# A Mamba-2 layer with an MoE head on 8 cores: x, the dt weights and the head's weights laid out by partition

### What is the reference?

```python
def reference(hidden_states, ...):
    # --- layer 0 (seq_postln) ---
    x = hidden_states                     # (8, 2048, 4096) float32
    x = _layernorm(x + mamba(x, in_proj_w, ..., out_proj_w), axis=-1)
    x = _layernorm(x + ffn(x, W_up, gate_w, expert_bias, lora_A, lora_B), axis=-1)
    return x

# mamba: H = 64 heads, P = 64, N = 128, G = 8, K = 4, I = 4096
proj = jnp.einsum('bld,pd->blp', hidden_states, in_proj_w)
gate = proj[..., :I]
hbc = proj[..., I:I + CONV_DIM]
dt = proj[..., -H:]
...
xBC = jax.nn.silu(conv)                   # causal convolution of 4 taps over hbc
...
dt_p = jax.nn.softplus(dt + dt_bias)
dA = jnp.exp(dt_p * A)
def step(state, inp):
    dA_t, dtx_t, B_t, C_t = inp
    state = state * dA_t[..., None, None] + dtx_t[..., None] * B_t[:, :, None, :]
    y_t = jnp.einsum('bhpn,bhn->bhp', state, C_t)
    return (state, y_t)
...
yn = (yg * lax.rsqrt(var + EPS)).reshape(B, L, I) * norm_weight
yn = yn * jax.nn.silu(gate)
out = jnp.einsum('bli,di->bld', yn, out_proj_w)

# ffn: E = 4 experts, R = 8
logits = x_flat @ gate_w.T + expert_bias
one_hot = jax.nn.one_hot(jnp.argmax(logits, axis=-1), E, dtype=x_flat.dtype)
base_out = jnp.einsum('bth,oh->bto', x, W_up)
z = jnp.einsum('nh,erh->ner', x_flat, lora_A)
d = jnp.einsum('ner,ehr->neh', z, lora_B) * SCALE
delta = jnp.einsum('neh,ne->nh', d, one_hot)
return base_out + delta.reshape(B, T, H)
```

### Which lines change?

The host lays x out as (stretch, quarter of the features, partition, 8 feature tiles, 512 times), so that one DMA brings a quarter of a stretch, 128 partitions with one row of 16 KB each, where eight DMAs with rows of 2 KB did. 128 DMAs for x become 16, still in the order of the stretches; the semaphore of a quarter counts one DMA. The dt weights come as one row of 8 KB for each partition, where each partition read 32 pieces of 256 B. The head's gate and LoRA weights come as one array with its zeros already in it, one row of 8 KB for each partition, where two DMAs read pieces of 16 B and 128 B into a tile that was cleared before. The residual's loads of x in the second stage read the new layout: rows of 2 KB as before, 16 KB apart where they were 8 KB apart.

```diff
--- before.py
+++ after.py
@@ -78,8 +78,9 @@
     def dint(name, r, c, dt):
         return nc.dram_tensor(name, [r, c], dt, kind="Internal").ap().tensor
 
-    xt = din("xt", DM, L)
-    win_t = din("win_t", 81 * 128, DM)
+    xt = din("xt", NT * 4 * 128, 8 * TT)
+    win_t = din("win_t", 80 * 128, DM)
+    wdt_in = din("wdt_in", 128, 32 * 64)
     wout_t = din("wout_t", 32 * 128, DM)
     wup_t = din("wup_t", 32 * 128, DM)
     cw_in = din("cw_in", 128, 192)
@@ -88,9 +89,8 @@
     alog = din("alog", 1, 64)
     dvec = din("dvec", 1, 64)
     nw_in = din("nw_in", 128, 32)
-    gwT = din("gwT", DM, 4)
+    ag_in = din("ag_in", 128, 32 * 64)
     ebias = din("ebias", 1, 4)
-    loraA_T = din("loraA_T", DM, 32)
     loraB_st = din("loraB_st", 32, DM)
     cst_in = din("cst_in", 128, 512)
     hbc_sp = dint("hbc_sp", CONV, HP, BF16)
@@ -106,6 +106,10 @@
 
     def rows(t, w, r0, nr, c0, ncol):
         return bass.AP(t, r0 * w + c0, [[w, nr], [1, ncol]])
+
+    def xrows(tt, dc):
+
+        return bass.AP(xt, ((tt * 4 + dc // 8) * 128 * 8 + dc % 8) * TT, [[8 * TT, 128], [1, TT]])
 
     ar32 = stack.enter_context(nc.sbuf_tensor("AR", [128, ARENA_F32], F32))
     ar16 = ar32.bitcast(BF16)
@@ -302,7 +306,7 @@
     VS = Steps(sem("v_st"), "mean sq var")
     AS = Steps(sem("a_st"), "ln rstd")
     a_stp = sem("a_stp")
-    v_sub, g_h, v_h, a_h, g_ag = sem("v_sub"), sem("g_h"), sem("v_h"), sem("a_h"), sem("g_ag")
+    v_sub, g_h, v_h, a_h = sem("v_sub"), sem("g_h"), sem("v_h"), sem("a_h")
     PH = Steps(sem("p_head"), "z lgT ohT sel")
     VH = Steps(sem("v_head"), "lg zb lgt max oh ohT zm")
 
@@ -589,7 +593,8 @@
             if mat == 1:
                 j = tt * 32 + oc
                 e.wait_ge(d_lo[j % 4], 16 * (j // 4 + 1))
-            e.dma_start(xs[G % 3], rows((xt, h1f_sp)[mat], L, oc * 128, 128, tt * TT, TT)).then_inc(d_xs[G % 3], 16)
+            src = xrows(tt, oc) if mat == 0 else rows(h1f_sp, L, oc * 128, 128, tt * TT, TT)
+            e.dma_start(xs[G % 3], src).then_inc(d_xs[G % 3], 16)
 
         def load_ln(j):
             k, tt, ic = job(j)
@@ -649,7 +654,7 @@
                 m, r = n
                 i, it = order[m]
                 if i == 0:
-                    e.wait_ge(d_x[it][r], 16 * 8)
+                    e.wait_ge(d_x[it][r], 16)
                 if r == 0:
                     if it == 0:
                         e.wait_ge(*w_sem(i))
@@ -762,7 +767,7 @@
             if G in head_at:
                 t = head_at[G]
                 e.wait_ge(a_h, 32 * (t + 1))
-                e.wait_ge(d_ag, 32)
+                e.wait_ge(d_ag, 16)
                 e.wait_ge(d_bst, 16)
                 for dc in range(32):
                     mm = e.matmul(PSG[0:64, 0:TT], ag[:, dc * 64:(dc + 1) * 64], ysl(t, dc),
@@ -1169,13 +1174,13 @@
                 e.dma_start(gbuf(tt * 32 + ic), rows(gate_sp, L, ic * 128, 128, tt * TT, TT)).then_inc(
                     d_gg[tt][ic // 8], 16)
 
-        e.dma_start(bfap(O_T[0], [[64, 32], [1, 64]]),
-                    bass.AP(win_t, 80 * 128 * DM, [[DM, 128], [128, 32], [1, 64]])).then_inc(d_wdt, 16)
+        e.dma_start(wdt, rows(wdt_in, 2048, 0, 128, 0, 2048)).then_inc(d_wdt, 16)
         for i in range(3):
             load_tile(i)
         for it in range(NT):
-            for dc in range(32):
-                e.dma_start(xsl(it, dc), rows(xt, L, dc * 128, 128, it * TT, TT)).then_inc(d_x[it][dc // 8], 16)
+            for q in range(4):
+                e.dma_start(bfv(O_BIG + it * 32768 + q * 8192, 8 * TT),
+                            rows(xt, 8 * TT, (it * 4 + q) * 128, 128, 0, 8 * TT)).then_inc(d_x[it][q], 16)
             if it == 0:
                 e.memset(zero, 0.0).then_inc(g_cst, 1)
                 e.memset(epsc, 1e-5).then_inc(g_cst, 1)
@@ -1248,14 +1253,9 @@
         load_gates(1)
         for s in range(4):
             e.wait_ge(d_ev[s], 16 * ev_count(s, NM - 1))
-        e.memset(ag, 0.0).then_inc(g_ag, 1)
         e.wait_ge(v_gt, 32)
         e.dma_start(bstT, rows(loraB_st, DM, 0, 32, 0, DM)).then_inc(d_bst, 16)
-        e.wait_ge(g_ag, 1)
-        e.dma_start(bfap(O_AG, [[64, 32], [1, 4]]),
-                    bass.AP(gwT, 0, [[4, 128], [128 * 4, 32], [1, 4]])).then_inc(d_ag, 16)
-        e.dma_start(bfap(O_AG + 64, [[64, 32], [1, 32]]),
-                    bass.AP(loraA_T, 0, [[32, 128], [128 * 32, 32], [1, 32]])).then_inc(d_ag, 16)
+        e.dma_start(ag, rows(ag_in, 2048, 0, 128, 0, 2048)).then_inc(d_ag, 16)
         for G, (mat, oc, tt) in enumerate(group):
             e.wait_ge(a_sq, G + 1)
             if G > 0:
@@ -1299,6 +1299,16 @@
     return np.ascontiguousarray(r.reshape(ntile * 128, 4096))
 
 
+def tile_k(w):
+    n = w.shape[1]
+    return np.ascontiguousarray(w.reshape(32, 128, n).transpose(1, 0, 2).reshape(128, 32 * n))
+
+
+def tile_x(x):
+    r = x.reshape(-1, 512, 4, 8, 128).transpose(0, 2, 4, 3, 1)
+    return np.ascontiguousarray(r.reshape(-1, 8 * 512))
+
+
 def make_consts():
     consts = np.zeros((128, 512), np.float32)
     ii, jj = np.arange(128)[:, None], np.arange(128)[None, :]
@@ -1320,7 +1330,8 @@
     consts = make_consts()
 
     common = dict(
-        win_t=tile_w(a["L0_attn_in_proj_w"].T, 81),
+        win_t=tile_w(a["L0_attn_in_proj_w"][:80 * 128].T, 80),
+        wdt_in=tile_k(a["L0_attn_in_proj_w"][80 * 128:].T),
         wout_t=tile_w(a["L0_attn_out_proj_w"].T, 32),
         wup_t=tile_w(a["L0_ffn_W_up"].T, 32),
         cw_in=np.ascontiguousarray(cw.reshape(48, 128, 4).transpose(1, 0, 2).reshape(128, 192)),
@@ -1329,14 +1340,14 @@
         alog=a["L0_attn_A_log"].reshape(1, 64),
         dvec=a["L0_attn_D"].reshape(1, 64),
         nw_in=np.ascontiguousarray(a["L0_attn_norm_weight"].reshape(32, 128).T),
-        gwT=np.ascontiguousarray(a["L0_ffn_gate_w"].T),
+        ag_in=tile_k(np.concatenate([a["L0_ffn_gate_w"].T, np.zeros((DM, 28), np.float32),
+                                     a["L0_ffn_lora_A"].reshape(32, DM).T], axis=1)),
         ebias=a["L0_ffn_expert_bias"].reshape(1, 4),
-        loraA_T=np.ascontiguousarray(a["L0_ffn_lora_A"].reshape(32, DM).T),
         loraB_st=np.ascontiguousarray(a["L0_ffn_lora_B"].transpose(0, 2, 1).reshape(32, DM)),
         cst_in=consts,
     )
     nc = build_mamba(L)
-    in_maps = [dict(common, xt=np.ascontiguousarray(x[b].T)) for b in range(B)]
+    in_maps = [dict(common, xt=tile_x(x[b])) for b in range(B)]
     res = run_bass_kernel_spmd(nc, in_maps, core_ids=list(range(B)))
     out = np.stack([np.ascontiguousarray(res.results[b]["out_fm"]).T for b in range(B)])
     return np.ascontiguousarray(out, dtype=np.float32)
```

### Where does the old version spend its time?

The page is one execution under the profiler, slowest core; times in us unless marked ns, Lnnn a source line. Parts: engine busy times, 40 slices in busy tenths (PEclk is TensorE's granted clock), DMA queues, the critical chain, the costliest instruction groups (busy, mean ns, idle before and its releaser), DMA issues.

```text
span 4570.3 us, 72344 instructions; the slowest of 8 cores (4550.9 to 4570.3 us)
## 1 busy us (share of the span) xinstructions
PE 4359.3 (95%) x22962; PEld 2062.7 (45%) x23412; DVE 2321.9 (51%) x3493; ACT 1464.1 (32%) x2589; POOL 1695.7 (37%) x1617
## 2 busy tenths in 40 slices
PE   4899999999999999999999779999999999999996
PEld 2444544444544454454445324444444444444442
DVE  0147676676766767676676244433332333233344
ACT  0025555545455554555544221112111111110000
POOL 6014434343443433434334311113443344324455
PEclk9999999999999999999999889999999999999998
DMA  9645556555556555555533898867886676569885
GB/s 123 109 94 109 109 94 111 110 99 104 109 97 111 101 104 112 104 103 109 108 68 67 188 151 196 199 172 225 237 237 182 205 232 222 191 204 276 286 268 191
DMA packets 410047, 698.68 MB, mean 153 GB/s; under 512 B 121512, under 2 KB 256808, under 8 KB 379560
## 3 DMA queue, kind: packets, MB, share of 16 engines
q1 hardware_dynamic: 296680, 399.30, 32.6%
q0 software_dynamic: 48480, 177.26, 24.9%
q10 hardware_dynamic: 64512, 117.47, 7.2%
HBM read 667.66 MB, written 245.42 MB: 200 GB/s over the span
## 4 chain that ended last, share of the span: by engine, by line
PE 49%; DVE 16%; ACT 15%; issue 9%; DMA 4%; POOL 4%; SPq 2%; DVEq 1%; ACTq 1%; another core or an unknown queue 0%; POOLq 0%
PE PS L750 35%; PE PS L660 11%; DVE AR L1003 9%; ACT L865 3%; POOL AR L1241 3%; ACT L840 3%; ACT AR L800 2%; ACT AR L863 2%; DVE AR L1046 2%; DVE AR L1043 2%; SPq L497 2%; DVE AR L1034 1%; ACT AR L849 1%; DMA AR<-xt 1%; ACT AR L840 1%
## 5 line engine op out<-in xcount | busy, mean ns | idle before, releaser
L660 PE MATMUL PS<-AR 128*128 128x512 bf16 x9960 | 2214.0, 380 | 79.8 <-DMA AR<-xt 65.0
L750 PE MATMUL PS<-AR 128*128 128x512 bf16 x8022 | 1800.5, 381 | 70.2 <-DVE AR L1069 42.1
L660 PEld LDWEIGHTS PS<-AR 128*128 128x128 bf16 x10240 | 998.2, 98 | 1236.9 <-issue 86.7
L750 PEld LDWEIGHTS PS<-AR 128*128 128x128 bf16 x8192 | 792.0, 98 | 1043.3 <-issue 118.2
L1003 DVE SCALAR_TENSOR_TENSOR AR<-AR 128x256 f32<-128x256 bf16 x1152 | 714.8, 627 | 179.6 <-ACT AR L800 95.9
L1269 POOL TENSOR_TENSOR AR<-AR 128x512 f32<-128x512 f32 x248 | 362.8, 1463 | 1138.0 <-ACT AR L900 1138.0
L1100 DVE TENSOR_TENSOR AR<-PS,AR 128x512 f32<-128x512 f32 x256 | 177.0, 691 | 1048.5 <-PE PS L750 1035.6
L900 ACT ACTIVATE AR<-AR 128x512 f32<-128x512 f32 x256 | 161.3, 630 | 1237.9 <-DVE AR L1100 1237.7
L1241 POOL TENSOR_TENSOR AR<-AR 128x512 f32<-128x512 f32 x128 | 162.1, 1266 | 834.5 <-DVE AR L1046 834.5
L941 DVE CAST AR<-PS 128x512 bf16<-128x512 f32 x320 | 218.1, 682 | 280.3 <-PE PS L660 280.2
L1212 POOL TENSOR_TENSOR AR<-AR 128x512 bf16<-128x512 bf16 x128 | 133.3, 1041 | 511.2 <-ACT AR L849 511.2
(11 more groups left out here) (121 smaller groups left out, 2932.9 us busy)
## 6 DMA issues: line engine op xcount, KB each, us to landing
AR<-win_t POOLq DMA_DIRECT2D x80, 1024.0 KB, 8.5
AR<-wu_bf SPq DMA_DIRECT2D x75, 1024.0 KB, 7.1
AR<-wo_bf SPq DMA_DIRECT2D x64, 1024.0 KB, 7.5
wo_bf<-wout_t POOLq DMA_DIRECT2D x32, 1024.0 KB, 16.2
wu_bf<-wup_t POOLq DMA_DIRECT2D x32, 1024.0 KB, 15.9
AR<-xt SPq DMA_DIRECT2D x128, 256.0 KB, 7.2
r_sp<-AR ACTq DMA_DIRECT2D x128, 256.0 KB, 7.0
AR<-r_sp SPq DMA_DIRECT2D x128, 256.0 KB, 7.3
```

The source lines that it names most:

```text
L660: mm = e.matmul(ps[0:128, 0:TT], wtile(i)[:, dc * 128:(dc + 1) * 128], xsl(it, dc), start=(dc == 0), stop=(dc == 31))
L750: mm = e.matmul(ps[0:128, 0:TT], w2(tile_of[G], dc), ysl(tt, dc), start=(dc == 0 and mat == 0), stop=(dc == 31))
```

### How fast was the old version?

| | before |
|---|---|
| timed runs | median 4632.35 us of 3 (4566.68, 4632.35, 5432.74) |
| profiled execution | 4571.81 us |
| its span | 4570.3 us; cores 4550.9 to 4570.3 us |
| PE busy | 4359.3 us (95%) |
| DVE / ACT / POOL busy | 2321.9 (51%) / 1464.1 (32%) / 1695.7 us (37%) |
| granted TensorE clock, core 2 | 0.985 |
| DMA | 698.68 MB, mean 153 GB/s |

### What was predicted before the run?

The prediction took TensorE to set the pace, fed at the start by x at the DMA engines' rate. Sum: 4571.8 - 31 (start) - 5 (stage turn) = 4536 us, 8 times in 10 between 4495 and 4580 us.

### What happened to the run time?

Change in run time: -0.27%.

| | before | after |
|---|---|---|
| median of all timed runs | 4575.65 us (11 runs) | 4560.71 us (11 runs) |
| fastest run | 4566.68 us | 4549.52 us |
| ratio of the times | | 0.9973, 95% interval 0.9961 to 0.9984 |
| profiled execution / its span | 4571.81 / 4570.3 us | 4559.63 / 4558.1 us |

The kernel became 0.27% faster, about 12 us. The prediction was 4536 us, 36 us less than before. In some executions one die ran at a lower granted clock (up to 5432.74 us before and 5202.24 us after); the ratios here leave these out, the medians of all runs do not.

The account below looks back on a forecast made before the run.

Parts of the forecast that it names:

- The start is bound by the rate of the DMA engines, and what is won there is kept: Before 185.8 us TensorE waits 65.0 us for x, bound by DMA rate, not issue; time won there stays won.
- The queue that brings x and the weights writes 130 GB/s at the start because of short rows, and long rows bring 155 GB/s: First 300 us: q0 writes 25.70 MB in 197 us; at the 155 GB/s of long weight rows, 166 us.
- TensorE's unbroken stretch begins near 155 us, 31 us earlier: At the start: long rows of x and dt weights give back about 31 us; the stretch had begun at 185.8 us.
- The head's load in long rows gives 5 us at the stage turn: At the stage turn: one long-row load replaces two small-piece loads taking up to 28.1 us, leaving more room; 5 us counted.
- The wider stride of the residual's loads costs nothing: Second stage: the residual's loads keep rows of 2 KB; nothing counted for their wider stride.
- The slower outcome that I held against it: Eight cores' reads already bound the start, quarters land coarsely, stride slows 128 residual loads some 0.3 us each: about 4610 us.

### Why was the prediction wrong?

The main cause: a DMA that nobody touched, the zero padding of the convolution in 6144 pieces of 8 B, stood at the head of SyncE's queue, which also carries the stores of results. The DMA engines took one packet from each queue in turn. With x in long rows a packet of x carried 7.3 KB instead of 0.94 KB, so the padding landed after 143.6 us instead of 67.3 us and the stores waited behind it. VectorE copies each finished product out of PSUM into one of four store buffers (the evacuation); these stayed full, and TensorE stood 26.2 us (median of the cores) where it had not stood before. With the padding issued after x, that wait was gone, TensorE's unbroken stretch began at 152.7 us instead of 176.1 us, and the kernel took 4531.01 us, 0.9905 of the kernel before, where the change as made took 4560.71 us, 0.9973.

The Trainium skill, page "DMA: Bandwidth & Descriptors", section "Queues, rings and completion order", says that each engine goes round robin between the queues it has work for, a packet at a time. The traces agree: from 30 to 80 us, x's queue moved 5352 packets and the padding's 5354 in the kernel before, and 1122 each in the changed one.

Point by point:

- The start is bound by the rate of the DMA engines, and what is won there is kept: right for the kernel before, where TensorE waited for x alone, and right that it is kept. In the changed kernel the last wait of the start was another, for the stores. The start of the unbroken stretch and the end of the first stage, 2400 us later, moved by the same amount, 9.8 and 10.4 us.
- The queue that brings x and the weights writes 130 GB/s at the start because of short rows, and long rows bring 155 GB/s: the rate was reached (157 GB/s by the same sum over 300 us; over all queues of a core, 165 to 166 GB/s against 118 to 123 from 20 to 100 us), but the cause was read wrongly. With the padding moved behind x and x still in rows of 2 KB, the rate in the same window was 152 to 155 GB/s. Most of the slowness came from the padding's pieces, each of which took a turn from a 0.94 KB packet of x; the rows themselves were worth the step from 152-155 to 167-168 GB/s. This is the step to learn from: I compared two stretches of one queue, 0 to 300 and 600 to 900 us, and gave the whole difference to its row length. SyncE's queue moved packets beside it in both (13192 and 16521), but the 6144 pieces of the padding ran in the first alone, while TensorE waited for x.
- TensorE's unbroken stretch begins near 155 us, 31 us earlier: this is the term that failed, with 9.8 us measured (185.9 to 176.1 us). TensorE's wait for x did fall by 31.0 us (66.2 to 35.2 us), and its products ahead of the stretch took about 5 us less, at a granted clock of 1.00 from 60 to 100 us where 0.84 to 0.88 stood before; the new wait for the evacuation took 26.2 us back. The sum held x as the only thing that TensorE waits for there; it left out that products must be stored to free their buffers, and that the stores share the engines with x. That the wait for x fell by just the 31 us of the sum is luck. The sum took the two rates over 25.70 MB, all that this queue wrote in 300 us, while 19.5 MB are needed ahead of the stretch; for these the same rates give 24 us (19.5 MB at 130 GB/s less 19.5 MB at 155 GB/s). Where only the layout differed and the padding came after x, it moved the stretch by 14.0 us.
- The head's load in long rows gives 5 us at the stage turn: right in sign and roughly in size. The turn became 8.2 us shorter (115.8 to 107.6 us). With the small pieces put back it was 112.7 us, so about 5 us of it are the head's load, as far as a scatter of the cores of 12 us lets it be read; the wait for the residual's addition, 12.8 us before, 8.4 after and 12.2 with the pieces put back, follows the load clearly.
- The wider stride of the residual's loads costs nothing: right. They landed after 7.2 us before and 7.1 us after (median), and from the stage turn to the last product it took 1823.5 us before and 1825.1 us after.
- The slower outcome that I held against it named the coarser rhythm of whole quarters and the stride. Neither showed. What held the gain back was not on that list.

The start, laid out by single parts, in the start of the unbroken stretch: 185.9 us before; 179.5 with the dt weights alone in long rows; 166.7 with only the padding moved behind x; 176.1 with the change; 152.7 with both. So the layout is worth 14.0 us where the padding is out of the way (166.7 to 152.7) and 9.8 us where it is in the way; and the padding costs 19.2 us beside short rows and 23.4 us beside long ones, in two different ways. Beside short rows it takes turns from x. Beside long rows it hardly slows x, and starves together with all that queues behind it. With the padding issued as early but on ScalarE's queue the stretch began at 161.0 us and TensorE did not wait for the evacuation: 15.1 of the 23.4 us were the order within one queue. The other 8.3 us come when the padding and the stores both run beside x: its slowest load then landed 134 to 140 us after its issue (over the cores), against 129 to 133 us beside the padding alone, with the stores held back as in the change as made, and 130 to 132 us beside the stores alone.

What stays open: the padding beside x could have been made one with longer pieces; this was not tried. Why the padding and the stores each leave x's last landing the same when one of them is away, and delay it together, was not taken apart. By how much the padding on its own queue shortens the whole kernel is not settled either: its ratio, 0.9967 (0.9943 to 0.9991), overlaps that of the change as made, 0.9973 (0.9961 to 0.9984).

### What carries over to other kernels?

Where a load is bound by the DMA engines, list every queue that has packets in that stretch, with packet counts and not bytes: a DMA of 48 KB in 8 B pieces cost this kernel 19 to 23 us. Lengthening one stream's packets can slow another queue for each of its packets (here from 5354 to 1122 packets in 50 us), so look at what small-piece DMA stands at the head of the queues that carry stores, and whose buffers fill behind it; move it to a time when the engines are free. When a long wait is shortened, ask which resource behind it (here four store buffers) was covered by that wait until now.

### What did the runs show of the hardware?

- Two queues with work advanced packet for packet, whatever the sizes seen here: 5352 to 5354 with packets of 0.94 KB against 8 B, 1122 to 1122 with 7.3 KB against 8 B. The 8 B pieces were not put together into larger packets: with 6144 of them the padding's queue counted 6160 packets up to 160 us (core 4) in the run where it was alone on ScalarE's:

```profile
q10 hardware_dynamic: 6160, 0.05, 5.4%
```

- One store's issue on SyncE took 82.7 us in the changed kernel, with the padding not landed ahead of it in the same queue; 5.8 us at most with the padding late, and 0.33 us at most with the padding on ScalarE's queue.
- With all eight cores loading x with a cast from float32 to bf16, the profiled core moved 165 to 168 GB/s at a DMA share of 1.02 to 1.04 (20 to 100 us of the changed kernel, with the padding early and late); the queue of x alone wrote 8.18 MB in 50 us, 164 GB/s. With rows of 2 KB and the padding late it was 152 to 155 GB/s, and 7.15 MB in 50 us, 143 GB/s, for the queue alone. The shorter rows cost about a tenth.
